# Second attention of a two-layer block: a loop over head pairs with two pairs written out in each round

**Profiler page.** The page is one execution under the profiler, slowest core; times in us unless marked ns, Lnnn a source line. Parts: engine busy times, 40 slices in busy tenths (PEclk is TensorE's granted clock), DMA queues, the critical chain, the costliest instruction groups (busy, mean ns, idle before and its releaser), DMA issues. The chain is left out here.

```text
span 4671.0 us, 93718 instructions
## 1 busy us (share of the span) xinstructions
PE 4212.0 (90%) x31655; PEld 1763.7 (38%) x31657; DVE 3936.4 (84%) x4467; ACT 3677.7 (79%) x4724; POOL 746.8 (16%) x740
## 2 busy tenths in 40 slices
PE   4799999999999999999999999668999999999888
PEld 2233333333333333333333333354555555555455
DVE  5899999999999999999999999836666666666676
ACT  6899999999999999999999999425444444444465
POOL 1100000000000000000000000144444444444400
PEclk7899999999999999999999999679999999999999
DMA  7311111111111111111111111420000000000000
GB/s 224 108 39 37 29 39 36 30 39 36 29 39 36 29 39 36 29 39 36 30 39 36 30 39 27 129 63 5 4 3 3 2 4 3 3 2 4 16 8 12
DMA packets 82165, 162.68 MB, mean 35 GB/s; under 512 B 18116, under 2 KB 39584, under 8 KB 75332
## 3 DMA queue, kind: packets, MB, share of 16 engines
q1 hardware_dynamic: 79956, 156.38, 14.3%
q0 software_dynamic: 2048, 4.21, 0.3%
HBM read 124.77 MB, written 39.96 MB: 35 GB/s over the span
## 5 line engine op out<-in xcount | busy, mean ns | idle before, releaser
L679 ACT ACTIVATE wave<-ps_steps 128x1024 f32<-128x1024 f32 x2560 | 2489.6, 1461 | 2.1 <-PE ps_steps L635 2.1
L717 DVE SCALAR_TENSOR_TENSOR acc<-wave,acur,acc 128x2048 f32<-128x2048 f32 x1024 | 2409.3, 2353 | 51.2 <-ACT wave L679 14.9
L635 PE MATMUL ps_steps<-mrow,kneg 52*128 52x512 bf16 x5120 | 992.6, 384 | 50.9 <-ACT wave L679 50.9
L635 PE MATMUL ps_steps<-qst,kneg 52*128 52x512 bf16 x5120 | 971.8, 376 | 0.0
L635 PE MATMUL ps_steps<-mrow,kst 52*128 52x512 bf16 x5120 | 971.7, 376 | 0.0
L635 PE MATMUL ps_steps<-qst,kst 52*128 52x512 bf16 x5120 | 971.6, 376 | 0.0
L1573 ACT ACTIVATE pr<-ps_s,nb 128x640 f32<-128x640 f32 (+7 forms) x512 | 375.5, 738 | 558.4 <-DVE nb L1612 557.4
L1594 POOL TENSOR_TENSOR pr<-pr,ri 128x640 f32<-128x640 f32 (+7 forms) x512 | 578.4, 1148 | 663.8 <-DVE ri L1617 663.1
L1612 DVE TENSOR_REDUCE nb<-ps_s 128x1 f32<-128x640 f32 (+7 forms) x512 | 363.9, 752 | 357.1 <-PE ps_s L1466 357.1
L635 PEld LDWEIGHTS ps_steps<-mrow,kneg 52*128 52x128 bf16 x5120 | 245.3, 93 | 1042.9 <-ACT wave L679 1024.6
L667 ACT ACTIVATE wt<-acc 128x2048 f32<-128x2048 f32 x257 | 605.1, 2355 | 3.1 <-DVE acc L717 3.1
(11 more groups left out here) (267 smaller groups left out, 2897.5 us busy)
## 6 DMA issues: line engine op xcount, KB each, us to landing
qst<-qs SPq DMA_DIRECT2D x128, 240.0 KB
qst<-qs SPq DMA_DIRECT2D x128, 160.0 KB
qs<-qp SPq DMA_DIRECT2D x60, 256.0 KB, 3.8
qst<-qs SPq DMA_DIRECT2D x128, 80.0 KB
w<-in_w SPq DMA_DIRECT2D x32, 256.0 KB
ks<-kp SPq DMA_DIRECT2D x24, 256.0 KB, 3.6
kst<-ks SPq DMA_DIRECT2D x128, 48.0 KB
kneg<-ks SPq DMA_DIRECT2D x128, 48.0 KB
```

Source lines behind the costliest of these rows:

```text
L635: last = nc.tensor.matmul(ps[:, slot[m], a, :], k, q, start=start, stop=stop, skip_group_check=True)
L679: nc.scalar.activation(wave[:, f, qh, :, :], ps[:, slot[m], :, :], ACT.Sin, scale=TURN).then_inc(sines, 1)
L717: nc.vector.scalar_tensor_tensor(out=total, in0=wave[:, f], scalar=acur[:, w, f:f + 1], in1=total, op0=ALU.mult, op1=ALU.add).then_inc(sum ...
```

**Timings so far.**

| what | value |
|---|---|
| median of three runs | 4667.75 us (4664.86 to 4677.32) |
| profiled execution, its own time | 4673.05 us |
| its span | 4671.0 us, 93718 instructions |
| PE busy (TensorE matmul) | 4212.0 us, 90% |
| DVE busy (VectorE) | 3936.4 us, 84% |
| ACT busy (ScalarE) | 3677.7 us, 79% |
| POOL busy (GpSimd) | 746.8 us, 16% |
| granted TensorE clock, mean | 0.968 |
| second attention, first to last score matmul (L1461) | 3183.4 to 4398.5 us |

**Task.**

```python
h = _layernorm(x, axis=-1) * (1 + ca) + sa
q = jnp.einsum('bsd,hed->bhse', h, wq)
k = jnp.einsum('bsd,hed->bhse', h, wk)
v = jnp.einsum('bsd,hed->bhse', h, wv)
scores = jnp.einsum('bhse,bhte->bhst', q, k) / scale
scores = jnp.where(causal_mask, NEG, scores)
weights = jax.nn.softmax(scores, axis=-1)
heads = jnp.einsum('bhst,bhte->bhse', weights, v)
x = x + ga * (heads.transpose(0, 2, 1, 3).reshape(b, s, H * D_HEAD) @ wo.T)
```

**Modification.** All five engines (SyncE, TensorE, ScalarE, GpSimd, VectorE) get the same new loop head; the bodies of the steps are unchanged. Two of the five are shown.

```diff
     NX = STEPS // 4
+    ROUND = 2
...
-            with sp.Fori(0, HP) as i:
-
-                sp.wait_ge(side_mm, i * STEPS + (PRE + 9))
-                sp.dma_start(wo[:], g.src["wo1"][i]).then_inc(wo_in, 16)
-
-                sp.wait_ge(side_mm, i * STEPS + (PRE + 24))
-                sp.dma_start(wqkv[:], g.src["wqkv1"][i + 1]).then_inc(wqkv_in, 16)
+            with sp.Fori(0, HP // ROUND) as r:
+                for u in range(ROUND):
+                    i = r * ROUND + u
+                    sp.wait_ge(side_mm, i * STEPS + (PRE + 9))
+                    sp.dma_start(wo[:], g.src["wo1"][i]).then_inc(wo_in, 16)
+                    sp.wait_ge(side_mm, i * STEPS + (PRE + 24))
+                    sp.dma_start(wqkv[:], g.src["wqkv1"][i + 1]).then_inc(wqkv_in, 16)
...
-            with pe.Fori(0, HP) as i:
-                for t in range(STEPS):
-                    scores(i, t)
-                    turn(i, t, 0)
...
+            with pe.Fori(0, HP // ROUND) as r:
+                for u in range(ROUND):
+                    i = r * ROUND + u
+                    for t in range(STEPS):
+                        scores(i, t)
+                        turn(i, t, 0)
...
```

More of the change, by code:

```diff
@@ L1509, in turn_y @@
                 last.then_inc(turned_y, 1)
-            with pe.Fori(0, HP) as i:
-                for t in range(STEPS):
-                    scores(i, t)
-                    turn(i, t, 0)
[L1515 to L1522, removed]
+            with pe.Fori(0, HP // ROUND) as r:
[4 more added lines that the diff above has]
+                        turn(i, t, 0)
+                        if t % 4 == 0:
+                            add_heads(i, t, t)
+                        else:
+                            next_batch(i, t)
+                        turn(i, t, 1)
+                        value(i, t)
+                        turn(i, t, 2)
+                        turn(i, t, 3)
             for t in range(6):
@@ L1560, in _ @@
             nc.scalar.activation(credit[:, 11:12], credit[:, 0:1], ACT.Exp).then_inc(loaded, 1)
[L1561 to L1579, removed]
+            with act.Fori(0, HP // ROUND) as r:
+                for u in range(ROUND):
+                    i = r * ROUND + u
+                    for t in range(STEPS):
+                        b, q = step(t)
+                        W = P * (q + 1)
+                        act.wait_ge(turned, i * PER + (first_chunk(t - 1) + UC))
+                        for hh in range(2):
+                            act.wait_ge(shift, i * (2 * STEPS) + (2 * t + hh + 1))
+                            if q >= 4:
+                                src = ps_s[:, hh, :, :].rearrange("p a n -> p (a n)")[:, 0:W]
+                            else:
+                                src = ps_s[:, hh, t % 2, 0:W]
+                            nc.scalar.activation(pr[:, t % NP, hh, 0:W], src, ACT.Exp, bias=nb[:, t % NP, hh:hh + 1],
+                                                 accum_out=rs[:, t % NP, hh:hh + 1]).then_inc(exped, 1)
+                        if t % 4:
+                            act.wait_ge(side_mm, i * STEPS + (PRE + t + 1))
+                            take_projection(b + 1, SLOT[t % TB]).then_inc(side_done, 1)
+                        if chunks[(t - LAG) % STEPS] > ACT_CHUNK:
+                            move_third(i, t)
@@ L1588, in _ @@
         def _(pool):
[L1589 to L1595, removed]
+            with pool.Fori(0, HP // ROUND) as r:
+                for u in range(ROUND):
+                    i = r * ROUND + u
+                    for t in range(STEPS):
+                        W = P * (t % TB + 1)
+                        for hh in range(2):
+                            pool.wait_ge(inverse, i * (2 * STEPS) + (2 * t + hh + 1))
+                            nc.gpsimd.tensor_tensor(pr[:, t % NP, hh, 0:W], pr[:, t % NP, hh, 0:W],
+                                                    ri[:, t % NP, hh:hh + 1].to_broadcast([P, W]), ALU.mult).then_inc(normed, 1)
         @block.vector
@@ L1664, in add_y @@
                     nc.vector.bn_aggr(g.mv[:, t, :], g.st[:, t, :]).then_inc(aggr, 1)
[L1666 to L1677, removed]
+            with v.Fori(0, HP // ROUND) as r:
+                for u in range(ROUND):
+                    i = r * ROUND + u
+                    for t in range(STEPS):
+                        shifts(i, t)
+                        for c in range(max(2, chunks[(t - LAG) % STEPS])):
+                            if c < chunks[(t - LAG) % STEPS]:
+                                move(i, t, c)
+                            if c < 2:
+                                invert(i, t, c)
+                            if c == 0 and t % 4 == 0:
+                                add_wo(i, t, t)
+                            if c == 1 and t % 4 == 1:
+                                take(i, t, t - 4)
             for t in range(6):
```

**Outcome.** About level: a run takes 0.43% less time than it did.

The kernel with two pairs in each round takes 4647.89 us (median of five runs, 4646.55 to 4652.89). Before took 4669.97 us (median of five, 4664.86 to 4677.32). The ratio is 0.9957, with a 95% interval of 0.9946 to 0.9968: faster by about 22 us. The profiled execution took 4646.55 us, its span is 4644.7 us.

A forecast was written before the change was run, and what follows sets the result against it. TensorE was taken to set the pace of the second attention, its eight loop rounds being the stage. Four boundaries fewer at 6.1 us give 24.5 us, from 4667.75 to 4643 us, range 4631 to 4663.

The forecast's parts named there:

- The mechanism and the sum: Second attention's loop: four of seven inner round boundaries go, no work is added, gaining 4 x 6.1 = 24.5 us.
- The size: Cost of a boundary in the second attention's loop, read at the first one: about 6.1 us, four gone for 24.5 us.
- A boundary's price: At a round boundary of the second attention: the jump itself and slower matmuls after the idle time, about 6.1 us.
- TensorE waits there for its own instructions: At round boundaries all engines jump at about the same place and TensorE waits for its instructions; gap of 3.38 us.
- the gain lies on its path: TensorE sets the second attention's pace, so removing four boundaries shortens the kernel by the full 24.5 us.
- The rival, instruction supply: Doubled body makes TensorE run out of instructions once more per pair: 8 x 6.1 = 49 us, about 4692 us; slower: 0.09.
- the waits would need about as many register instructions as before: In the new loop, waits count from a product and sum of the round's register, folded without notable extra instructions.

**Why the prediction was right, and what it had only half.**

The prediction was 4643 us in a range of 4631 to 4663; measured were 4647.89 us, 22.1 us under before (4669.97 us in the same comparison).

**The main cause.** Four of the seven places are gone at which TensorE and VectorE jump back to the head of a long body and stand still for about 3 us. Over each such place the work took 5.62 us more than the same work inside a body. With two pairs written out in each round, no pause and no slow stretch is left between the first and the second pair. With no loop at all, and so no boundary, the kernel took 4633.85 us.

**The mechanism and the sum held.** The prediction priced a boundary at 6.1 us, since the same three steps took 19.84 us over the first boundary and 13.72 us inside a body, and took four boundaries away: 24.5 us. In the kernel after, the stretch between two pairs written out one behind the other takes exactly 13.72 us, and the three boundaries left still pause for 2.93 to 3.44 us.

**The size was a little high.** The first boundary is one of the dearer ones. Over all seven, the two batches around a boundary take 5.62 us more than their pace, between 4.5 and 6.4 us, and 4 x 5.62 = 22.5 us. The stage shrank by 21.6 us, and the medians differ by 22.1 us. A term that occurs seven times should be read at more than one place.

**A boundary's price has two parts.** The pause is 3.3 us on average (3.38 at the first boundary), and the rest is TensorE's clock: at the first boundary the first step behind the pause takes 6.61 us, where it takes 3.87 us inside a body. This is the busy table of the kernel before, by stretches of its first boundary (start:end, length, busy time of PE, PEld, DVE, ACT and POOL with counts, then the granted clock, where 1.00 is full speed, DMA share and GB/s):

```profile
3326.00:3331.00 5.00, 4.98 (x32) 2.79 (x33) 3.06 (x8) 2.31 (x7) 3.32 (x2) 1.00 0.02 3
3331.00:3336.50 5.50, 1.86 (x12) 0.79 (x10) 2.33 (x6) 3.10 (x6) 3.74 (x2) 0.94 0.02 4
3336.50:3338.50 2.00, 1.93 (x13) 1.68 (x14) 0.49 (x2) 0.55 (x3) 0.00 (x0) 0.50 0.05 12
3338.50:3340.50 2.00, 2.00 (x5) 0.86 (x5) 0.89 (x3) 0.26 (x2) 0.40 (x1) 0.50 0.00 0
3340.50:3343.10 2.60, 2.60 (x14) 1.42 (x12) 1.39 (x4) 0.04 (x1) 0.40 (x1) 0.59 0.00 0
3343.10:3347.10 4.00, 4.00 (x32) 2.73 (x30) 3.04 (x8) 2.38 (x7) 0.96 (x2) 1.00 0.00 0
```

After 3.38 us without a matmul the clock is 0.50, which is 1.2 of 2.4 GHz, for more than 4 us. The 3.38 us and the 2.74 us by which that step is longer add up to 6.12 us, and the prediction had both parts in its price, since it compared whole stretches and not only the pause.

**That TensorE waits there for its own instructions, and so the gain lies on its path, was half of it.** With two pairs in a round on TensorE alone the kernel took 4664.93 us, a gain of 4.4 us of 22 (6.9 us by the stage in the trace). VectorE too stands still behind its jump, 2.8 us, hidden in the kernel before behind TensorE's 3.9 us. With TensorE's jump gone, TensorE ran some 3 us into the next pair and then waited 1.09 and 0.67 us for VectorE's moves, and the clock fell all the same, so that 3.6 of 5.6 us stayed. With the other four engines changed and TensorE left alone the kernel took 4670.72 us, nothing gained. With TensorE and VectorE changed together it took 4651.2 us, with an interval that overlaps that of the full change, and its stage, 1203.6 us, was as short as that of the full change, 1205.7 us. The sum came out because the change moved every engine at once; that part was luck, as the same argument used on TensorE's loop alone would have promised over 20 us and got 4 to 7.

**The rival, instruction supply, named the right object and the wrong place.** I feared that a body of twice the length would starve TensorE once more in every pair (4692 us). Straight code does not starve it: the pairs written out pass into each other at full pace, and the kernel without any loop loaded 1.23 MB of instructions in the stage with no stop on the way. It is the jump that stops the engine, and only where the body is long. A kernel with half a pair in each round, fifteen boundaries for seven, which does as many steps but takes only two of the four batches, twice as often, and one pair's weights throughout, took 4631.83 us. There TensorE's branch took 0.21 us instead of 3.35 to 3.87 us, and 0.09 MB of instructions were loaded in the stage instead of 1.54 MB. ScalarE shows the same: with one pair in its body it is 0.3 us from branch to next instruction, with two 3.1 to 3.3 us. That the engine stands still because it waits for the load is inferred from three things: each of the seven stops has a load in it (one packet on each of two instruction queues, where the 114 packets of the stage come one in 11 us on average), a loop that is not loaded again has no stop, and a load without a jump does not stop the engine.

The Trainium skill ("Runtime: NRT & Kernel Launch", section "Instruction fetch mechanics") states that TensorE holds 2048 instructions and most other engines 512, and that "A taken branch whose target isn't in the current 2-page window forces a DMA fetch of the target page before execution can continue". The traces agree in kind. They put the limit lower than these two figures, if each instruction leaves one row in the trace. A round of TensorE in the kernel before has 2038 rows (912 matmuls, 912 weight loads, 214 others) and pays; the unchanged loop of the first attention with 1503 rows (704 matmuls, 704 weight loads, 95 others) and the half-length loop with 1021 do not. VectorE pays with 418 rows in a round and does not with 210; ScalarE pays with 598 and does not with 300. Where between these the limits lie was not tried. The page goes on that kernels prefer full unrolling where possible, branches being one reason; here the half-length loop, at 4631.83 us, was no slower than no loop at all, at 4633.85 us.

**That the waits would need about as many register instructions as before** held: apart from matmuls TensorE has 1126 rows for a pair before and 2250 for two pairs after, and inside a body a batch takes 36.80 us in both kernels.

**What to carry to other kernels.**

Price a loop boundary by comparing the same steps over the boundary and inside the body, at several boundaries, and look at the sequencer's rows of every engine there: the time from branch to the next round's first instruction was 0.3 us or about 3 us, and a shorter stop hides behind a longer one. If a jump is dear, look whether instructions are loaded again in every round; if so, the body is likely too long for what the engine holds. Writing out more rounds makes the jumps fewer. Cutting the body in half made them free here and gave 37 us where doubling it gave 22, in a kernel that leaves part of the work's data out; a loop of half pairs that does the full work was not built. Change all engines that stop, since removing the longest stop alone shows the next one.

**What the runs showed of the hardware.**

- A taken branch on TensorE took 3.35 to 3.87 us with 1824 matmuls and weight loads in the body, and 0.21 us with 912, and also with 1408 in the loop of the first attention. On VectorE the branch row itself stays at 0.07 us, and the stop shows only as the distance to the next instruction, 2.8 to 3.0 us.
- Two pauses of TensorE of 1.09 and 0.67 us, close together, were followed by a granted clock of 0.50, as one of 3.38 us was.
- A loop whose body is short enough is not loaded again: 7 instruction packets in 1187 us, none of them after the first jump, against 114 packets in 1217 us with the long body.
- The same stage with constant counts and no loop ran 0.14 us longer per batch of 36.80 us. Why was not tried.
